# All raw expert weights in their own buffers, query copies without a wait, and weight loads issued in one go

## The chip, the cores and the metric

The kernel runs on all eight cores of one Trainium2 chip, four on each die. Every core does the same work on four of the 32 sequences, with its own copy of the weights in memory, and the cores do not talk to each other. The metric is the device time of the slowest core, in microseconds (us); lower is better.

A core has TensorE (PE: matrix products, with PEld for its weight loads), VectorE (DVE), ScalarE (ACT), GpSimd (POOL) and SyncE (SP), which here only issues the DMAs. The engines run their own instruction streams in order and wait for each other through semaphores.

## The reference, cut to what matters

Each core holds 4 sequences of 128 tokens with 128 features. Four residual blocks follow one another, each behind a layer normalisation:

```
x = x + attn_topk(ln(x), ctx)      # stage A: 1 head, softmax over the 32 largest of 128 scores
x = x + ffn_hinge(ln(x))           # stage B: 64 units, 16 hinges each
x = x + cross_attn(ln(x), ctx)     # stage C: own layer norm, 16 heads of 64, gate tanh(0.5)
x = x + moe(ln(x))                 # stage D: 8 experts 128 -> 512 -> 128, the best 2 of 8 by gate

h  = gelu(einsum('btd,edh->bteh', x, W1) + b1)
eo = einsum('bteh,ehd->bted', h, W2) + b2
out = einsum('bte,bted->btd', g, eo)
```

The expert weights are 8 x (128 x 512) + 8 x (512 x 128) numbers of 32 bits. Their products are made in float16 in two parts: each weight is split into a high part and a remainder.

## The kernel before

**Stages.** The stages overlap on the engines. Stage A's scores, masks and values come first. While VectorE looks for the 32 largest scores, TensorE makes keys and values of stage C (`fill(0)` to `fill(15)`: eight products with `wk`, L359, and eight with `wv`, L362) and ScalarE copies them to `kT` and `vC` (L699). Stage B follows, then the third normalisation, whose result VectorE writes to `xn` (L911), TensorE transposes (L343) and ScalarE copies with scale and bias (L783).

**Queries of stage C.** TensorE makes them in eight chunks for the first two sequences (`queries`, L470) and in four pairs for the other two (`queries_1`, L480). Two PSUM banks take turns, so that chunk c waits for the copy of chunk c - 2. The copies into `qT` are made by VectorE for chunks 0, 1, 6 and 7 (`copy_q0`, L1056), by ScalarE for chunks 2 to 5 (`copy_q`, L802), and by VectorE for the pairs (`copy_q1`, L1060). Then, for each of 16 groups of four heads: scores (L501), their maxima (`maxima`, L1037), exponentials on ScalarE (L810), reciprocal of the sums (L1045), the multiplication by it on GpSimd (L330), the transposes (`turn_p`, L512), a copy on VectorE (`copy_p`, L1052) and the product with the values (L526).

**Expert weights.** SyncE loads each expert in two transfers of 256 KB (L248, L249). GpSimd splits it with six operations (`split_expert`, L289 to L298): two scalings in place, two high parts, two remainders; each expert done raises `e_split` by one. The raw weights of experts 0, 1 and 2 lie in `qT`, in parts that the queries fill later; those of experts 3 to 7 lie in `w1raw` and `w2raw`. GpSimd splits expert 0 in stage A, experts 1 and 2 behind stage B's bias, expert 3 behind the third normalisation, and experts 4 to 7 after the last multiplication of stage C.

**What sets the order.** All instruction streams are written out by hand, in program order per engine. Three things belong to the place of the change. VectorE waits in front of its first query copy until `e_split` is 4 (`E // 2`), then until it is 3 (`IN_QT`); ScalarE waits in front of chunk 2's copy until it is 3. SyncE holds the loads back five times: until `a_p` is 2 (two heads' masked weights) before expert 0 and `wv`; until `x_a` is 2 before expert 1; until `xn_ok` is 8 before expert 2 and `wq`; until `b_r` is 5 before experts 3 and 4; until `b_g` is 1 before experts 5 to 7, `wo` and `b2e`.

Of the kernel before, what the change touches and what calls it, by code (L numbers as in the profile page):

```python
# [26 lines left out]
P = 128  # L27
B = 32
J = B // CORES
# [4 lines left out]
JP = J // 2  # L34
# [4 lines left out]
PE_H = INNER - DVE_H  # L39
UNITS = 2 * J  # L40
E, HID = 8, 512
# [37 lines left out]
def build(nc, t, out):  # L79
    with ExitStack() as ctx:  # L80
        def sb(name, shape, dt=F32):
            return ctx.enter_context(nc.sbuf_tensor(name, shape, dt))

        def sem(name):
            return ctx.enter_context(nc.semaphore(name))

        def blk(a, j, n=1):
            return a[:, P * j:P * (j + n)]
# [10 lines left out]
        wv = sb("wv_sb", [P, CH * P])  # L99
        wo = sb("wo_sb", [P, CH, P])  # L100
        qT = sb("qT", [P, CH, N])
        IN_QT = 3
        w1raw = sb("w1raw", [P, E - IN_QT, HID])
        w2raw = sb("w2raw", [P, E - IN_QT, HID])
        raw = [(qT[:, e, :], qT[:, e + IN_QT, :]) if e < IN_QT else (w1raw[:, e - IN_QT, :], w2raw[:, e - IN_QT, :])
               for e in range(E)]
        ident = blk(wa, A_ID)

        stats = sb("stats", [P, J, 6])
# [74 lines left out]
        def bank(b):  # L184
            return ps[:, b, :]

        def pair(a, p):
# [16 lines left out]
        ld_e = [sem(f"ld_e{e}") for e in range(E)]  # L204
# [4 lines left out]
        var_ok, std_ok, xn_ok, turned, xT_ok = map(sem, ("var_ok", "std_ok", "xn_ok", "turned", "xT_ok"))  # L209
# [3 lines left out]
        a_max, a_neg, a_exp, a_p, a_t, a_tc, a_o, x_a = map(sem, ("a_max", "a_neg", "a_exp", "a_p", "a_t", "a_tc", "a_o", "x_a"))  # L213

        b_c1, b_diag, b_s, b_r, b_mac, b_g, b_o, bias_b, x_b = map(sem, (
            "b_c1", "b_diag", "b_s", "b_r", "b_mac", "b_g", "b_o", "bias_b", "x_b"))
# [5 lines left out]
        e_split, d_hi, d_lo, d_x32, d_lg, d_lgs, d_gap, d_tanh, d_gate, d_gt, d_gtc, d_b2, d_b2a = map(sem, (  # L222
            "e_split", "d_hi", "d_lo", "d_x32", "d_lg", "d_lgs", "d_gap", "d_tanh", "d_gate", "d_gt", "d_gtc", "d_b2",
            "d_b2a"))
# [3 lines left out]

            return blk(bank(L1[0] if s == STEPS - 1 and i else L2[s % 2]), i)

        E_A, E_B, E_C = 1, IN_QT, IN_QT + 1
        NF = CH + 2 * J
        NORM_D = 3

# [3 lines left out]
        @block.sync  # L238
        def _(sp):
            sp.dma_start(x[:, :], t["x"]).then_inc(ld_x, 16)  # L240
            sp.dma_start(wa[:, :], t["wa"]).then_inc(ld_wa, 16)
            sp.dma_start(ctxT[:, :], t["ctxT"]).then_inc(ld_ctx, 16)
            sp.dma_start(cols[:, :], t["cols"]).then_inc(ld_cols, 16)
            sp.dma_start(rows[:, :], t["rows"]).then_inc(ld_rows, 16)
            sp.dma_start(wk[:, :], t["wk"]).then_inc(ld_wk, 16)

            def load_expert(e):
                sp.dma_start(raw[e][0], t["w1"][e]).then_inc(ld_e[e], 16)  # L248
                sp.dma_start(raw[e][1], t["w2"][e]).then_inc(ld_e[e], 16)  # L249

            sp.wait_ge(a_p, JP)
            load_expert(0)
            sp.dma_start(wv[:, :], t["wv"]).then_inc(ld_wv, 16)
            sp.wait_ge(x_a, JP)
            load_expert(1)
            sp.wait_ge(xn_ok, 2 * J)
            load_expert(2)
            sp.dma_start(wq[:, :], t["wq"]).then_inc(ld_wq, 16)
            sp.wait_ge(b_r, PE_H // 2)
            load_expert(3)  # L260
            load_expert(4)
            sp.wait_ge(b_g, 1)
            for e in range(5, E):
                load_expert(e)
            sp.dma_start(wo[:, :, :], t["wo"]).then_inc(ld_wo, 16)
            sp.dma_start(b2e[:, :], t["b2e"]).then_inc(ld_b2e, 16)
            for j in range(J):

                sp.wait_ge(d_comb, JP * (E * (j // JP) + E - 1) + j % JP + 1)
                sp.dma_start(out[:, P * j:P * (j + 1)], blk(acc, j)).then_inc(stored, 16)  # L270
            sp.wait_ge(stored, 16 * J)


        @block.gpsimd
        def _(pool):
            own = Own(pool, pool_own)
            pool.memset(eps[:, 0:1], LN_EPS)
            pool.memset(eps[:, 1:2], LN_EPS * LN_EPS).then_inc(eps_ok, 1)
            pool.wait_ge(ld_wa, 16)
            pool.wait_ge(ld_cols, 16)  # L280
            pool.tensor_tensor(diag[:, :, :], ident.unsqueeze(1).to_broadcast([P, PE_H, P]),
                               cols[:, C_W2:C_W2 + PE_H].unsqueeze(2).to_broadcast([P, PE_H, P]),
                               ALU.mult).then_inc(b_diag, 1)


            def split_expert(e):
                w1, w2 = raw[e]
                pool.wait_ge(ld_e[e], 32)
                one = own.did(pool.tensor_scalar(w1, w1, float(W1SCALE), 0.0, ALU.mult, ALU.add))  # L289
                two = own.did(pool.tensor_scalar(w2, w2, float(W2SCALE), 0.0, ALU.mult, ALU.add))  # L290
                own.after(one)
                three = own.did(pool.tensor_scalar(w1hi[:, e, :], w1, 1.0, 0.0, ALU.mult, ALU.add))
                own.after(two)
                four = own.did(pool.tensor_scalar(w2hi[:, e, :], w2, 1.0, 0.0, ALU.mult, ALU.add))
                own.after(three)
                pool.tensor_tensor(w1lo[:, e, :], w1, w1hi[:, e, :], ALU.subtract)
                own.after(four)
                pool.tensor_tensor(w2lo[:, e, :], w2, w2hi[:, e, :], ALU.subtract).then_inc(e_split, 1)  # L298

            def add_bias(bias, normed, mark):  # L300

                pool.wait_ge(xn_ok, normed)
                xv = x[:, :].rearrange("p (j d) -> p j d", j=J)
                pool.tensor_tensor(xv, xv, bias.unsqueeze(1).to_broadcast([P, J, P]), ALU.add).then_inc(mark, 1)

            pool.wait_ge(ld_rows, 16)
            pool.wait_ge(a_wvo, 1)
            own.did(pool.tensor_tensor(boA[:, :], blk(wvo, 1), blk(rows, R_BO), ALU.add))
            own.after()
            add_bias(boA[:, :], J, bias_a)  # L310
            for e in range(E_A):
                split_expert(e)

            add_bias(blk(rows, R_BOUT), 2 * J, bias_b)
            for e in range(E_A, E_B):
                split_expert(e)
            pool.wait_ge(tg_ok, 1)
            own.did(pool.tensor_scalar(boC[:, :], blk(rows, R_BC), tgate[:, 0:1], 0.0, ALU.mult, ALU.add))

            pool.wait_ge(xn_ok, 3 * J)  # L320
            for e in range(E_B, E_C):
                split_expert(e)
            for u in range(2 * UNITS):
                if u == 4:
                    own.after()
                    add_bias(boC[:, :], 3 * J, bias_c)

                pool.wait_ge(c_rec, u + 1)
                pv = pr[:, u % 4, :].rearrange("p (a n) -> p a n", n=P)
                pool.tensor_tensor(pv, pv, prec[:, u % 4, :].unsqueeze(2).to_broadcast([P, 4, P]),  # L330
                                   ALU.mult).then_inc(c_norm, 1)
            for e in range(E_C, E):
                split_expert(e)
# [351 lines left out]
        def _(act):  # L685
# [109 lines left out]


            def copy_q(c):
                if c == 2:

                    act.wait_ge(e_split, IN_QT)  # L800
                act.wait_ge(q_mm, c + 1)
                act.activation(qT[:, c, 0:HALF], bank(FILL[c % 2])[:, 0:HALF], ACT.Copy, scale=-SCALE_C).then_inc(q_copy, 1)  # L802

# [23 lines left out]
            for c in range(2, CH - 2):  # L827
                copy_q(c)
                if c == 3:
                    copy_x_c(1)  # L830
# [50 lines left out]
        def _(dve):  # L881
# [116 lines left out]
            for k in range(DVE_H):  # L998
# [3 lines left out]
                w2 = cols[:, C_W2 + h:C_W2 + h + 1]  # L1002
# [51 lines left out]
            def copy_q0(c):  # L1054
                dve.wait_ge(q_mm, c + 1)
                dve.tensor_scalar(qT[:, c, 0:HALF], bank(FILL[c % 2])[:, 0:HALF], -SCALE_C, None, ALU.mult).then_inc(q_copy0, 1)  # L1056
# [46 lines left out]
                    next(steps, None)  # L1103


            dve.wait_ge(e_split, E // 2)
            dve.wait_ge(e_split, IN_QT)
            copy_q0(0)
            copy_q0(1)
            maxima(0)  # L1110
# [215 lines left out]
```

## Time and profile before

| | |
|---|---|
| median of 3 runs | 149.12 us (148.98 to 160.44) |
| the profiled execution | 149.53 us |
| its slowest core | core 6, span 147.8 us |
| PE busy | 125.9 us (85%) |
| DVE busy | 104.4 us (71%) |
| ACT busy | 102.0 us (69%) |
| POOL busy | 65.8 us (45%) |
| bytes moved by DMA | 8.07 MB, mean 55 GB/s |

The span runs from a core's first to its last instruction; the execution's own time is longer by what lies around it. The busy shares are means over stages in which different engines set the pace. PE is busiest, yet it is idle in the middle of the kernel: two of the page's 40 slices (40.7 to 48.0 us) show it at 4 and 2 tenths, and its granted clock stands at 7, 5 and 8 tenths from 44.3 to 55.4 us, while all but one of the other slices show a clock of 9 tenths or more.

### The profile page before, as it was taken

The numbers are of one execution on the slowest core, as the hardware profiler recorded it, in microseconds if no ns is written. First come the engines' busy times: TensorE is split into PE (matmuls) and PEld (weight loads), VectorE is DVE, ScalarE is ACT, GpSimd is POOL, SyncE is SP. The second block draws the span as 40 slices with busy tenths as digits, with TensorE's granted clock in tenths as the row PEclk, the third lists the DMA queues.
The fourth block names the chain that finished last, engine by engine and source line by source line (L and its number), as shares of the span: only waits on it lengthen the run. The fifth ranks groups of instructions, "written<-read, shape, count | busy, mean of one in ns | idle before, by whom it ended". The sixth has DMA issues, their size and how long they took to land.

```text
span 147.8 us, 3217 instructions; the slowest of 8 cores (144.4 to 147.8 us)
## 1 busy us (share of the span) xinstructions
PE 125.9 (85%) x1136; PEld 97.1 (66%) x1136; DVE 104.4 (71%) x308; ACT 102.0 (69%) x290; POOL 65.8 (45%) x76
## 2 busy tenths in 40 slices
PE   0199989979942999999999779997949999999993
PEld 0067444456322668778878668986838899989993
DVE  0776995495722059955777998599999997776584
ACT  4147997594660548478877478899771898997960
POOL 0060419699365005763543348999998000000000
PEclk9999999999997589999999999999995999999999
DMA  4940295267992000000000000000000000100001
GB/s 107 238 150 0 42 232 154 59 232 209 234 328 82 0 0 0 0 7 0 7 2 0 0 4 0 0 4 0 0 0 4 2 0 4 36 4 2 0 4 36
DMA packets 4208, 8.07 MB, mean 55 GB/s; under 512 B 600, under 2 KB 1120, under 8 KB 4192
## 3 DMA queue, kind: packets, MB, share of 16 engines
q1 hardware_dynamic: 4192, 7.86, 18.9%
q8 instruction: 9, 0.15, 0.4%
q14 instruction: 7, 0.06, 0.1%
HBM read 7.60 MB, written 0.26 MB: 53 GB/s over the span
## 4 chain that ended last, share of the span: by engine, by line
PE 54%; DVE 18%; ACT 12%; issue 5%; DMA 4%; POOL 4%; SPq 1%; DVEq 0%
ACT pr L810 5%; PE ps L591 4%; PE ps L593 4%; PE ps L592 4%; DMA ctxT_sb<-ctxT 4%; PE ps L501 4%; PE ps L547 4%; PE ps L548 3%; PE ps L549 3%; PE ps L443 3%; PE ps L470 3%; PE ps L362 3%; PE ps L542 3%; DVE kT L1182 3%; PE ps L480 3%
## 5 line engine op out<-in xcount | busy, mean ns | idle before, releaser
L810 ACT ACTIVATE pr<-ps,nmax 128x128 f32<-128x128 f32 x64 | 22.7, 378 | 10.6 <-DVE nmax L1037 10.6
L330 POOL TENSOR_TENSOR pr<-pr,prec 128x512 f32<-128x512 f32 x16 | 16.7, 1042 | 26.0 <-DVE prec L1045 25.9
L859 ACT ACTIVATE kT<-ps,cols_sb 128x256 f32<-128x256 f32 x44 | 17.5, 475 | 5.8 <-PE ps L549 5.5
L591 PE MATMUL ps<-w2hi,kT 128*128 128x128 f16 x88 | 16.0, 224 | 3.1 <-DVE vA L1198 2.1
L547 PE MATMUL ps<-xhi,w1hi 128*128 128x256 f16 x64 | 17.9, 279 | 0.0
L548 PE MATMUL ps<-xlo,w1hi 128*128 128x256 f16 x64 | 17.9, 279 | 0.0
L549 PE MATMUL ps<-xhi,w1lo 128*128 128x256 f16 x64 | 17.7, 277 | 0.0
L593 PE MATMUL ps<-w2hi,kT 128*128 128x128 f16 x88 | 16.1, 225 | 0.0
L592 PE MATMUL ps<-w2lo,kT 128*128 128x128 f16 x88 | 16.1, 225 | 0.0
L1182 DVE TENSOR_TENSOR kT<-kT 128x1024 f16<-128x1024 f32 x10 | 12.7, 1269 | 4.0 <-ACT kT L873 3.9
L1037 DVE TENSOR_REDUCE nmax<-ps 128x4 f32<-128x512 f32 x16 | 10.6, 680 | 6.2 <-PE ps L501 6.2
L810 ACT ACTIVATION_READ_ACCUMULATOR pr<-ps,nmax 128x1 f32 x64 | 13.9, 216 | 0.0
L873 ACT ACTIVATE kT<-kT 128x1024 f16<-128x1024 f32 x11 | 11.6, 1054 | 0.9 <-ACT kT L859 0.4
L512 PE MATMUL ps<-wa_sb,pr 128*128 128x128 f32 x64 | 10.3, 283 | 2.3 <-POOL pr L330 2.3
L591 PEld LDWEIGHTS ps<-w2hi,kT 128*128 128x128 f16 x88 | 8.9, 101 | 4.2 <-ACT vC L873 2.3
L1052 DVE COPY pts<-ps 128x512 f32<-128x512 f32 x16 | 10.8, 678 | 0.4 <-PE ps L512 0.3
L470 PE MATMUL ps<-x,wq_sb 128*128 128x256 f32 x16 | 6.5, 548 | 4.6 <-DVE qT L1056 4.6
L501 PE MATMUL ps<-kT,qT 64*128 64x128 f32 x128 | 10.2, 304 | 0.0
L512 PEld LDWEIGHTS ps<-wa_sb,pr 128*128 128x128 f32 x64 | 6.9, 140 | 4.7 <-POOL pr L330 3.8
L501 PEld LDWEIGHTS ps<-kT,qT 64*128 64x128 f32 x128 | 8.6, 204 | 2.2 <-issue 2.2
L343 PE MATMUL ps<-wa_sb,xn 128*128 128x128 f32 x16 | 4.0, 329 | 6.4 <-DMA wa_sb<-wa 6.2
L1198 DVE SCALAR_TENSOR_TENSOR vA<-ps,gw,vA 128x128 f32<-128x128 f32 x28 | 8.5, 343 | 0.7 <-PE ps L593 0.7
(151 smaller groups left out, 347.4 us busy)
## 6 DMA issues: line engine op xcount, KB each, us to landing
qT<-w SPq DMA_DIRECT2D x6, 256.0 KB, 3.1
w1raw<-w SPq DMA_DIRECT2D x5, 256.0 KB, 4.7
w2raw<-w SPq DMA_DIRECT2D x5, 256.0 KB, 5.6
wk_sb<-wk SPq DMA_DIRECT2D x1, 512.0 KB, 7.4
wv_sb<-wv SPq DMA_DIRECT2D x1, 512.0 KB, 5.5
wq_sb<-wq SPq DMA_DIRECT2D x1, 512.0 KB, 4.4
wo_sb<-wo SPq DMA_DIRECT2D x1, 512.0 KB, 7.4
wa_sb<-wa SPq DMA_DIRECT2D x1, 384.0 KB, 4.9
```

Source lines behind the costliest of these rows:

```text
L330: pool.tensor_tensor(pv, pv, prec[:, u % 4, :].unsqueeze(2).to_broadcast([P, 4, P]), ALU.mult).then_inc(c_norm, 1)
L501: ins = pe.matmul(blk(bank(2 * (n % 2) + e), a), qT[r, 4 * g + a, P * j:P * (j + 1)], kT[r, 4 * g + a, P * j:P * (j + 1)], start=True, sto ...
L512: ins = pe.transpose(blk(bank(PT[u % 2]), a), blk(pr[:, u % 4, :], a), ident)
L547: pe.matmul(dst, wh, ah, start=True, stop=False)
L548: pe.matmul(dst, wh, al, start=False, stop=False)
L549: return pe.matmul(dst, wl, ah, start=False, stop=True)
L591: pe.matmul(result(s, i), hh, w2hi[:, e, w], start=(c == 0), stop=False)
L592: pe.matmul(result(s, i), hh, w2lo[:, e, w], start=False, stop=False)
L593: ins = pe.matmul(result(s, i), hl, w2hi[:, e, w], start=False, stop=(c == HC - 1))
L810: ins = act.activation(blk(pr[:, u % 4, :], a), blk(bank(u % 4), a), ACT.Exp, scale=-1.0, bias=nmax[:, u % 4, a:a + 1], accum_out=psums[:, ...
L859: act.activation(hid[s % 3][:, c, :], bank(L1[c])[:, 0:HALF], ACT.Gelu, scale=1.0 / W1SCALE, bias=cols[:, C_MB1 + k:C_MB1 + k + 1]).then_i ...
L1182: dve.tensor_tensor(hlo[s % 3], hid[s % 3], hhi[s % 3], ALU.subtract).then_inc(d_hlo, 1)
```

## The change

Two buffers now hold the raw weights of all eight experts, and `qT` holds queries only. With that the two waits for `e_split` in front of VectorE's first query copy are gone, and the one in front of ScalarE's copy of chunk 2. SyncE waits once, for `a_p`, and then issues every load; `wo` now stands ahead of experts 6 and 7. The indices at which GpSimd's splits stand in its stream (1, 3, 4) are the same as before. What is computed does not change.

```diff
@@ -99,11 +99,8 @@
         qT = sb("qT", [P, CH, N])
-        IN_QT = 3
-        w1raw = sb("w1raw", [P, E - IN_QT, HID])
-        w2raw = sb("w2raw", [P, E - IN_QT, HID])
-        raw = [(qT[:, e, :], qT[:, e + IN_QT, :]) if e < IN_QT else (w1raw[:, e - IN_QT, :], w2raw[:, e - IN_QT, :])
-               for e in range(E)]
+        w1raw = sb("w1raw", [P, E, HID])
+        w2raw = sb("w2raw", [P, E, HID])
@@ -245,24 +242,20 @@
             sp.wait_ge(a_p, JP)
             load_expert(0)
             sp.dma_start(wv[:, :], t["wv"]).then_inc(ld_wv, 16)
-            sp.wait_ge(x_a, JP)
-            load_expert(1)
-            sp.wait_ge(xn_ok, 2 * J)
-            load_expert(2)
+            for e in range(1, 3):
+                load_expert(e)
             sp.dma_start(wq[:, :], t["wq"]).then_inc(ld_wq, 16)
-            sp.wait_ge(b_r, PE_H // 2)
-            load_expert(3)
-            load_expert(4)
-            sp.wait_ge(b_g, 1)
-            for e in range(5, E):
+            for e in range(3, 6):
                 load_expert(e)
             sp.dma_start(wo[:, :, :], t["wo"]).then_inc(ld_wo, 16)
+            for e in range(6, E):
+                load_expert(e)
             sp.dma_start(b2e[:, :], t["b2e"]).then_inc(ld_b2e, 16)
@@ -795,9 +788,6 @@
             def copy_q(c):
-                if c == 2:
-
-                    act.wait_ge(e_split, IN_QT)
                 act.wait_ge(q_mm, c + 1)
@@ -1103,8 +1093,6 @@
-            dve.wait_ge(e_split, E // 2)
-            dve.wait_ge(e_split, IN_QT)
             copy_q0(0)
             copy_q0(1)
             maxima(0)
```

VectorE's stream at its first query copies, before:

```order
84 L911 TENSOR_SCALAR xn<-x_res,mv,rstd 128x128 [waits dve_own,turned,var_ok]
85 L911 TENSOR_SCALAR xn<-x_res,mv,rstd 128x128
86 L1056 TENSOR_SCALAR qT<-ps 128x256 [waits q_mm,e_split]
87 L1056 TENSOR_SCALAR qT<-ps 128x256 [waits q_mm]
88 L1037 TENSOR_REDUCE nmax<-ps 128x4 [waits c_s]
```

And with the change:

```order
84 L901 TENSOR_SCALAR xn<-x_res,mv,rstd 128x128 [waits dve_own,turned,var_ok]
85 L901 TENSOR_SCALAR xn<-x_res,mv,rstd 128x128
86 L1046 TENSOR_SCALAR qT<-ps 128x256 [waits q_mm] x2
87 L1027 TENSOR_REDUCE nmax<-ps 128x4 [waits c_s]
88 L1046 TENSOR_SCALAR qT<-ps 128x256 [waits q_mm]
```

The order is the same; the first copy no longer waits for `e_split`, only for its product.

SyncE's stream of loads behind its first six, before (names in brackets are the semaphores waited for; `qT` is the place of experts 0 to 2):

```order
7 L248 DMA qT<-w 128x512 [waits a_p]
8 L249 DMA qT<-w 128x512
9 L253 DMA wv_sb<-wv 128x1024
10 L248 DMA qT<-w 128x512 [waits x_a]
11 L249 DMA qT<-w 128x512
12 L248 DMA qT<-w 128x512 [waits xn_ok]
13 L249 DMA qT<-w 128x512
14 L258 DMA wq_sb<-wq 128x1024
15 L248 DMA w1raw<-w 128x512 [waits b_r]
```

And with the change:

```order
7 L245 DMA w1raw<-w 128x512 [waits a_p]
8 L246 DMA w2raw<-w 128x512
9 L250 DMA wv_sb<-wv 128x1024
10 L245 DMA w1raw<-w 128x512
11 L246 DMA w2raw<-w 128x512
12 L245 DMA w1raw<-w 128x512
13 L246 DMA w2raw<-w 128x512
14 L253 DMA wq_sb<-wq 128x1024
15 L245 DMA w1raw<-w 128x512
```

The transfers up to `wq` keep their order; the waits between them are gone.

## Rows read from the trace of the kernel before

**Rows 1.** The cores: span and mean granted TensorE clock.

```profile
core 5: 146.9 us, clock 0.988
core 6: 147.8 us, clock 0.965
```

**Rows 2.** The waits, core 6: waiting engine, tile, line, releaser: us, times, longest.

```profile
DVE qT L1056 <- POOL w2lo L298: 4.7, 1, 4.7
PE ps L470 <- DVE qT L1056: 4.6, 1, 4.6
```

**Rows 3.** The chain of waits, core 6, 40 to 54 us: start, us, what.

```profile
41.22 0.61 DVE xn L911 x2
...
41.90 0.62 POOL w1raw L289
...
46.53 0.43 DVE qT L1056
```

**Rows 4.** The timeline, core 6, 42 to 57 us: start, us, engine, line, operation [idle before].

```profile
42.02 0.38 PE L343 MATMUL ps<-wa_sb,xn 128*128 128x128 f32 x2
42.74 0.20 ACT L688 ACTIVATE scrap<-eps 128x1 f32<-128x1 f32 x1
47.01 3.83 PE L470 MATMUL ps<-x,wq_sb 128*128 128x256 f32 x8 [4.61 <-DVE qT L1056]
50.77 2.08 PE L501 MATMUL ps<-kT,qT 64*128 64x128 f32 x16
52.88 0.69 DVE L1037 TENSOR_REDUCE nmax<-ps 128x4 f32<-128x512 f32 x1 [5.59 <-PE ps L501]
54.23 1.10 PE L480 MATMUL ps<-x,wq_sb 128*128 128x256 f32 x4 [0.17 <-DVE qT L1056]
55.26 1.16 PE L501 MATMUL ps<-kT,qT 64*128 64x128 f32 x16
55.98 0.17 DVE L1045 RECIPROCAL prec<-psums 128x4 f32<-128x4 f32 x1
56.45 0.69 DVE L1037 TENSOR_REDUCE nmax<-ps 128x4 f32<-128x512 f32 x1 [0.31 <-PE ps L501]
```

**Rows 5.** Windows, core 6: busy PE, PEld, DVE, ACT, POOL, PEclk, DMA share, GB/s.

```profile
50.00:52.00 2.00, 2.00 (x13) 1.35 (x13) 0.00 (x0) 0.77 (x2) 0.00 (x0) 0.50 0.00 0
...
54.00:56.00 2.00, 1.82 (x17) 1.42 (x18) 1.64 (x5) 2.00 (x13) 0.00 (x0) 1.00 0.00 0
```

**Rows 6.** The timeline of VectorE on core 5: first query copy and first maxima.

```profile
46.88 0.75 DVE L1056 TENSOR_SCALAR qT<-ps 128x256 f32<-128x256 f32 x2 [4.71 <-POOL w2lo L298]
...
52.19 0.69 DVE L1037 TENSOR_REDUCE nmax<-ps 128x4 f32<-128x512 f32 x1 [4.55 <-PE ps L501]
```

**Rows 7.** Loads, core 6: timeline, DMA from 32 to 47 us, us to landing.

```profile
16.60 0.33 SPq L248 DMA_DIRECT2D qT<-w  x1
17.45 0.43 SPq L253 DMA_DIRECT2D wv_sb<-wv  x1
24.14 1.98 PE L362 MATMUL ps<-wv_sb,ctxT_sb 128*128 128x512 f32 x4
...
DMA packets 1611, 3.17 MB, mean 211 GB/s; under 512 B 193, under 2 KB 201, under 8 KB 1610
...
wv_sb<-wv SPq DMA_DIRECT2D x1, 512.0 KB, 5.5
wo_sb<-wo SPq DMA_DIRECT2D x1, 512.0 KB, 7.4
```

**Rows 8.** The timeline, core 6: VectorE and GpSimd side by side.

```profile
25.14 1.35 DVE L911 TENSOR_SCALAR xn<-x_res,mv,rstd 128x128 f32<-128x128 f32 x2
...
59.00 0.66 DVE L1060 TENSOR_SCALAR qT<-ps 128x512 f32<-128x512 f32 x1
59.16 1.04 POOL L330 TENSOR_TENSOR pr<-pr,prec 128x512 f32<-128x512 f32 x1 [0.81 <-DVE prec L1045]
...
107.20 1.66 POOL L289 TENSOR_SCALAR w1raw<-w1raw 128x512 f32<-128x512 f32 x1
```

More of the change, by code:

```diff
@@ L229, in result @@
             return blk(bank(L1[0] if s == STEPS - 1 and i else L2[s % 2]), i)
-        E_A, E_B, E_C = 1, IN_QT, IN_QT + 1
+        E_A, E_B, E_C = 1, 3, 4
         NF = CH + 2 * J
@@ L247, in load_expert @@
             def load_expert(e):
-                sp.dma_start(raw[e][0], t["w1"][e]).then_inc(ld_e[e], 16)
-                sp.dma_start(raw[e][1], t["w2"][e]).then_inc(ld_e[e], 16)
+                sp.dma_start(w1raw[:, e, :], t["w1"][e]).then_inc(ld_e[e], 16)
+                sp.dma_start(w2raw[:, e, :], t["w2"][e]).then_inc(ld_e[e], 16)
             sp.wait_ge(a_p, JP)
@@ L286, in split_expert @@
             def split_expert(e):
-                w1, w2 = raw[e]
+                w1, w2 = w1raw[:, e, :], w2raw[:, e, :]
                 pool.wait_ge(ld_e[e], 32)
```

## The prediction

> **What bounds the kernel now.** I read the cores first: the span of the slowest core is the time, and it is core 6 with 147.8 us, core 5 close behind with 146.9 [rows 1]. The profiled execution took 149.53 us, so 1.7 us lie around the span; the median of the three runs is 149.12, 0.4 below it. Then the waits of core 6: VectorE stood 4.7 us in front of its first query copy (L1056) until GpSimd had written `w2lo`, and in the same stretch TensorE stood 4.6 us in front of the query products (L470) until that copy was there [rows 2]. The other seven cores show the same pair of waits.
>
> The chain of waits tells what hangs together. `xn` of the third normalisation ends at 41.83; from there the chain runs through the six GpSimd operations that split expert 3 (41.90 to 46.51) and goes back to VectorE's copy at 46.53 [rows 3]. No data flow from that split into the copy: in the code it is only the `wait_ge(e_split, E // 2)` in front of it. ScalarE is not what is late there: its exponential table is in by 42.94 and it then waits for TensorE [rows 4].
>
> The second thing to see is the clock. TensorE's granted clock is 0.50 (1.2 GHz) from 50 to 52 us, behind the idle stretch, and back at 1.00 (2.4 GHz) from 54 [rows 5]. The same work at either level: eight matmuls of L470 span 3.83 us, four of L480 at full clock 1.10; sixteen of L501 take 2.08 and 1.16 [rows 4]. So the wait costs more than its own length.
>
> **The change, part by part.** *The two waits of VectorE go, with ScalarE's third.* The first copy can start when VectorE is done with `xn` and its product is there. The products of chunks 0 and 1 lie ahead of the transposes at 42.02, so `xn` decides: 41.83 + 0.04 = 41.87 instead of 46.53, that is 4.66 earlier.
>
> From there to VectorE's first `maxima` (L1037) it takes 52.88 - 46.53 = 6.35 us now [rows 3, 4]. At full clock I build it up: TensorE is free of the transposes at 42.40; four pairs of query matmuls (chunks 2 to 5) at 1.10 / 2 = 0.55 each end at 44.60; the scores start, and `maxima` follows 56.45 - 55.26 = 1.19 later [rows 4], at 45.79. The copies between fit: ScalarE's first follows its product (42.95) and is done at about 43.4, its second at 43.9; the fifth chunk needs the second only at 44.05. So the stretch takes 3.92 us, and `maxima` comes 7.1 us earlier on core 6. Of these, 2.4 us are clock that is not lost. That the clock stays up is a choice: the idle time on TensorE in that stretch shrinks from 4.6 us to gaps of 0.2 us or so. If it fell all the same, only the 4.66 would be gained.
>
> *The rest of the program follows that instant.* On core 6 from `maxima` to the end it is 147.8 - 52.88 = 94.9 us, on core 5 146.9 - 52.19 = 94.7 [rows 1, 6]. Nothing behind it is tied to another clock: weights are long there, so it moves as a block. Core 5 had regained its clock earlier (5.31 us from copy to `maxima`, [rows 6]) and gains 4.66 + (5.31 - 3.92) = 6.05: its new end is 140.85. Core 6's is 140.7. Core 5 becomes the slowest, and the span falls by 147.8 - 140.85 = 6.95.
>
> *What hid in the wait.* Splitting expert 3 is still done, at the same time, now beside the copies. GpSimd next owes the normalisation of the first head group; its reciprocal is there at 55.98 now [rows 4], 7.09 earlier at 48.9, and the split is over at 46.5: a margin of 2.4 us. The split's cover is the first scores and exponentials; if it were gone, the normalisation would be late next, and the transposes of `turn_p(0)` behind it. Do the two slow each other? The nearest rows: L1060, a VectorE copy out of PSUM like these, takes 0.66 us beside GpSimd's multiplication, and that takes 1.04, the mean of all sixteen [rows 8]. I count nothing. The bound above is six GpSimd operations stretched by 1.04 us each (1.66 instead of 0.62, [rows 8]), 6.2 us.
>
> *The loads go up.* Three expert loads no longer land in `qT`, and SyncE no longer stops four times; behind the first expert and `wv` it issues all the rest at once. From 16.60 on these are sixteen expert loads of 256 KB and `wv`, `wq` and `wo` of 512 KB, 5.77 MB. Issuing costs SyncE 0.43 us each and nobody waits for SyncE. No load arrives later than it is needed by itself: even at the 211 GB/s at which the backlog of 32 to 47 us moved [rows 7], `wq` (2.62 MB with all that is ahead of it) is in by 16.6 + 12.4 = 29 and the products need it shortly before 42; expert 3 by 16.6 + 14.9 = 31.5, needed at 41.9. The one that can suffer is `wv`. It is issued at 17.45, lands 5.5 us later at 22.95, and its first user starts at 24.14, its weights loaded 0.4 before that [rows 7]: 0.8 us to spare. Ends for the cost: 0 when what stands behind it in the queue leaves it alone, and 1.1 us when it takes the 7.4 us that `wo`, as large and with five experts ahead of it, took (24.85 against 23.75). Another transfer's landing matters through GpSimd: when expert 0 lands sets when its split runs, and the split beside `xn` made that pair 1.35 us long instead of 0.60 on core 6 [rows 3, 8]. A shifted landing may take away or add such a stall: -0.5 to +0.7 us. I take 0 for both, since `wv` had the same work ahead of it before.
>
> Sum: 149.53 - 6.95 = 142.6 us; on the median's footing 142.2. I say **142.4 us**.
>
> *A rule against it.* The rows say that transfers under a backlog land in 5.5 to 7.4 us [rows 7]. The Trainium skill, HBM Reference, section "Latency", puts an access at 0.2 us on average and 2 us at high load. All cores are now loading without a break when `wv` is under way; by that rule, an estimate from the page, `wv` lands 1.8 us later, 1.0 beyond its spare time, and the sum would be 143.6. By the rows as I took them it is 142.6.
>
> **The rivals.**
> - *The clock is not given back, or only on some cores.* Gain 4.7 on the core that decides: 144.8. For it: TensorE's busy share stays partial while chunks wait for copies. Against it: the same alternation of products and copies runs at 1.00 from 54 us on [rows 5]. 0.12.
> - *The backlog delays `wv`,* the mechanism of the rule above with its price from rows: 1.1 us late, perhaps with a stall of `xn` of 0.7 behind it: 143.7 to 144.4. For it: on SyncE's one queue `wv` has now 4.7 MB behind it. Against: what lies behind comes after it in the queue. 0.10.
> - *GpSimd takes over as the bound.* Split and copies block each other as in the last stage: the split ends at 46.5 + 6.2 = 52.7, 3.8 after the reciprocal, and the gain is 3.1: 146.4. Against: the copies read PSUM, and L1060's row shows no stretch. The Trainium skill, SBUF — State Buffer, section "Who interferes with whom", says that a VectorE instruction with at most one SBUF input, outside its two-port modes, leaves GpSimd alone; by that rule, the trace agrees. 0.04.
> - *Another wait is the real one,* so that the copy cannot start although the counter is gone: no change, 149.5. Against: at 41.9 all that it reads and writes is ready. 0.03.
> - *Slower.* The chip serves the queued transfers in equal shares, not in order. Then `wv`, twice as large as the others, ends with the whole 5.77 MB: 27.3 us at 211 GB/s, at 43.9, 20.2 us after its user wants to load it: 142.6 + 20 = 163. It decides once `wv` lands 7 us past its spare time, at 30.7 or later. Against: `wo`, twice as large too, landed 7.4 us after its issue with ten transfers ahead; in equal shares the first of those would have been as late, and `wv` itself came in order behind expert 0. 0.03.
>
> **How the numbers follow.** The forecast has 0.68, its own range 141.2 to 143.5. To that I add the first two rivals (0.22), up to 144.8 and a little for a backlog that costs both; below, a lost stall of `xn` (0.5) and 1 us for cores whose spans scatter: **140.8 to 145.6**. Left out are 0.10 of other cases and the tails. 2% of 149.12, what a measurement can tell from no change, is 3.0 us: the line lies at 146.1. Faster: 0.68 + 0.12 + 0.10 = 0.90; within 2%: 0.07; slower: 0.03.
>
> **What would show it.** Right: no wait of the first query copy for `w2lo`; the copy within 0.1 us of the end of `xn`; granted clock 1.00 throughout 42 to 54 us; the first `maxima` some 3.9 us behind the copy, the first normalisation waiting for its reciprocal and not the reverse; the tail still 94.7 to 94.9 us. Wrong: idle TensorE before L362 (at 24 us, `wv`), a low clock after 42 us, GpSimd's split longer than 4.6 us, or a first `xn` of the second normalisation that starts later than 25.1 on core 6.

## The result, and the profile after

| | before | after |
|---|---|---|
| median of the runs | 149.44 us (four runs, 148.98 to 160.44) | 142.33 us (four runs, 141.99 to 142.46) |
| profiled execution | 149.53 us, slowest core 6 with 147.8 | 142.37 us, slowest core 3 with 140.5 |

The ratio is 0.953, with a 95% interval of 0.949 to 0.957: 7.0 us less. Now and then all cores of a die run an execution at a lower granted clock and take longer, as in the 160.44 us here; such executions are in the medians and left out of the ratios, here and below. The forecast was 142.4 us.

The spans of the cores in the profiled execution after, to be held against [rows 1]:

```profile
core 0: 140.4 us, clock 1.000
...
core 3: 140.5 us, clock 0.988
core 4: 140.0 us, clock 1.000
core 5: 139.9 us, clock 0.988
...
core 7: 140.4 us, clock 1.000
```

Now the stretch of the change on core 3, in order of time (start and duration in us, engine, line, operation, output and inputs with their shapes, how many; in brackets the idle time before it and what ended it). The lines answer to [rows 3, 4]; L901 is the old L911, L1046 the old L1056, L1027 the old L1037.

```profile
41.34 0.60 DVE L901 TENSOR_SCALAR xn<-x_res,mv,rstd 128x128 f32<-128x128 f32 x2
41.86 0.91 DVE L1046 TENSOR_SCALAR qT<-ps 128x256 f32<-128x256 f32 x2
42.02 0.62 POOL L282 TENSOR_SCALAR w1raw<-w1raw 128x512 f32<-128x512 f32 x1 [3.80 <-DVE xn L901]
42.36 2.33 PE L463 MATMUL ps<-x,wq_sb 128*128 128x256 f32 x8
...
44.62 1.16 PE L494 MATMUL ps<-kT,qT 64*128 64x128 f32 x16
...
45.47 1.15 POOL L291 TENSOR_TENSOR w2lo<-w2raw,w2hi 128x512 f16<-128x512 f32 x1
45.81 0.69 DVE L1027 TENSOR_REDUCE nmax<-ps 128x4 f32<-128x512 f32 x1 [3.05 <-PE ps L494]
...
49.01 2.13 POOL L323 TENSOR_TENSOR pr<-pr,prec 128x512 f32<-128x512 f32 x2 [2.39 <-DVE prec L1035]
```

The copy starts 0.08 us before the recorded end of `xn` (the records overlap by that much); GpSimd's split of expert 3 runs from 42.02 to 46.62 beside the copies instead of in front of them. `maxima` follows the first copy by 3.95 us, where it took 6.35 on core 6 before.

The clock, from the windows of the same core (window, span, then for PE, PEld, DVE, ACT and POOL the busy time with the number of instructions, the granted clock, the DMA share, GB/s):

```profile
42.00:44.00 2.00, 2.00 (x10) 1.11 (x9) 0.70 (x2) 1.88 (x5) 1.98 (x4) 1.00 0.00 0
44.00:46.00 2.00, 2.00 (x20) 1.55 (x20) 0.19 (x1) 1.06 (x3) 2.00 (x3) 1.00 0.00 0
```

TensorE is busy throughout both windows and stays at 1.00 (2.4 GHz); before, 50 to 52 us had shown 0.50 [rows 5].

### The profile page after: what moved, and what is told of

Same layout as the page of the kernel before. It is cut to its first block, busy times and chain, and to the rows that moved or that the text cites. A ratio compares the mean times of both kernels' runs of the same rounds, so it can differ in the third digit from the quotient of the medians.

```text
span 140.5 us, 3215 instructions; the slowest of 8 cores (138.7 to 140.5 us)
## 1 busy us (share of the span) xinstructions
PE 123.2 (88%) x1136; PEld 94.9 (68%) x1136; DVE 104.5 (74%) x308; ACT 102.2 (73%) x290; POOL 65.8 (47%) x76
## 4 chain that ended last, share of the span: by engine, by line
PE 53%; DVE 21%; ACT 12%; issue 6%; DMA 4%; POOL 1%; SPq 1%; DVEq 0%
ACT pr L800 5%; DMA ctxT_sb<-ctxT 4%; PE ps L584 4%; PE ps L355 4%; PE ps L585 4%; PE ps L586 4%; DVE kT L1170 4%; PE ps L436 3%; PE ps L540 3%; PE ps L494 3%; PE ps L542 3%; PE ps L541 3%; PE ps L535 3%; PE ps L473 3%; PE ps L505 3%
## 5 line engine op out<-in xcount | busy, mean ns | idle before, releaser
L584 PE MATMUL ps<-w2hi,kT 128*128 128x128 f16 x88 | 15.5, 220 | 3.1 <-DVE vA L1186 2.1
L586 PE MATMUL ps<-w2hi,kT 128*128 128x128 f16 x88 | 15.6, 221 | 0.0
L585 PE MATMUL ps<-w2lo,kT 128*128 128x128 f16 x88 | 15.5, 221 | 0.0
L1027 DVE TENSOR_REDUCE nmax<-ps 128x4 f32<-128x512 f32 x16 | 10.6, 681 | 3.7 <-PE ps L494 3.7
L291 POOL TENSOR_TENSOR w2lo<-w2raw,w2hi 128x512 f16<-128x512 f32 x8 | 10.4, 1296 | 0.0
L289 POOL TENSOR_TENSOR w1lo<-w1raw,w1hi 128x512 f16<-128x512 f32 x8 | 10.2, 1276 | 0.0
L282 POOL TENSOR_SCALAR w1raw<-w1raw 128x512 f32<-128x512 f32 x8 | 6.0, 750 | 8.6 <-DMA w2raw<-w 4.8
L494 PE MATMUL ps<-kT,qT 64*128 64x128 f32 x128 | 9.3, 285 | 0.0
```

The lines of the kernel that those rows point to most:

```text
L494: ins = pe.matmul(blk(bank(2 * (n % 2) + e), a), qT[r, 4 * g + a, P * j:P * (j + 1)], kT[r, 4 * g + a, P * j:P * (j + 1)], start=True, sto ...
L584: pe.matmul(result(s, i), hh, w2hi[:, e, w], start=(c == 0), stop=False)
L585: pe.matmul(result(s, i), hh, w2lo[:, e, w], start=False, stop=False)
L586: ins = pe.matmul(result(s, i), hl, w2hi[:, e, w], start=False, stop=(c == HC - 1))
```

## The experiments

In the table, *wait* is what VectorE waits in front of its first query copy, *copy to maxima* the time from there to L1027, *stretch* the time from stage A's second pair of residual sums, ahead of the second normalisation, to the third `xn` of the third normalisation (the time in which GpSimd, loads and TensorE's values meet; 17.14 us where nothing is late), *tail* the time from `maxima` to the end of the span. These four are over the eight cores of the profiled execution. Each ratio is to the kernel before as run on the same chip as the variant; its median there was 148.77 us for *one wait away*, *waits back*, *loads held back* and the nine filling products, 148.97 for *after, again*, *busy gap, 5* and the next two versions, and 148.60 for the last two. Differences between the groups are therefore read from the ratios.

| kernel | median us | ratio (95% interval) | wait | copy to maxima | stretch, mean | tail |
|---|---|---|---|---|---|---|
| before | 149.44 | 1 | 4.71 | 5.03-6.35 | 17.28 | 94.6-94.9 |
| after | 142.33 | 0.953 (0.949-0.957) | 0 | 3.95-3.96 | 17.48 | 94.6-94.7 |
| after, again | 142.65 | 0.958 (0.954-0.962) | 0 | 3.95-3.96 | 17.50 | 94.6-94.8 |
| one wait away | 142.13 | 0.956 (0.951-0.960) | 0 | 3.95-3.96 | 17.18 | 94.7-94.8 |
| waits back | 149.19 | 1.002 (0.999-1.006) | 4.71 | 5.00-6.30 | 17.58 | 94.7-94.8 |
| loads held back | 142.06 | 0.954 (0.950-0.959) | 0 | 3.95-3.97 | 17.26 | 94.7-94.8 |
| busy gap, 5 | 146.93 | 0.987 (0.982-0.991) | 4.71-4.72 | 3.96-3.97 | 17.28 | 94.6-94.8 |

### Is it the wait of VectorE alone?

From the kernel before, one line less; the raw weights stay in `qT`, the other waits and the loads as they were.

```diff
-            dve.wait_ge(e_split, E // 2)
             dve.wait_ge(e_split, IN_QT)
```

> The kernel before with one line taken out, VectorE's wait for e_split 4 (E // 2). The wait for e_split 3, ScalarE's wait, the buffers in qT and all holds of the loads stay. My theory (only the wait for the fourth split costs, and the clock that falls behind it): e_split is 3 at 37.8 us on core 6, so the first query copy starts at the end of xn, 4.66 us earlier, at full clock: span of the slowest core 140 to 141, time 142.0 to 142.5, equal to the changed kernel or 0.2 better because wv has nothing queued behind it. Rival 1 (the separate buffers matter: the copies cannot run next to the split while qT holds raw weights, or other waits take over): 144 to 149. Rival 2 (the free loads bring part of the gain): this kernel stays 0.5 us or more behind 142.33.

Measured: 142.13 us, ratio 0.956. On core 3, in order of time:

```profile
41.03 0.60 DVE L911 TENSOR_SCALAR xn<-x_res,mv,rstd 128x128 f32<-128x128 f32 x2
41.55 0.91 DVE L1056 TENSOR_SCALAR qT<-ps 128x256 f32<-128x256 f32 x2
...
45.50 0.69 DVE L1037 TENSOR_REDUCE nmax<-ps 128x4 f32<-128x512 f32 x1 [3.05 <-PE ps L501]
```

The same picture as after, 3.95 us from copy to `maxima`. The ratio is that of the whole change within the intervals, so the gain sits in this line: the counter stood at 4 where the buffers need 3 (experts 0, 1 and 2 are those that lie in `qT`). The second wait, for 3, ends long before and costs nothing; the buffers of their own, ScalarE's wait and the loads in one go add nothing to it that these intervals show.

From the other side, the changed kernel with the waits put back, which no buffer needs there:

```diff
+            dve.wait_ge(e_split, E // 2)
+            dve.wait_ge(e_split, 3)
             copy_q0(0)
```

> The changed kernel with both waits of VectorE for e_split (4 and 3) put back; own buffers and loads in one go stay. My theory: the wait is 4.7 us again, TensorE's granted clock falls to 0.50 behind it and the first maxima comes 5 to 6.4 us after the copy; time 149.2 to 149.8, within 0.3 of the kernel before, plus some tenths if the backlog behind wv costs anything. Rival (buffers or loads bring some of the 7 us): below 148.5.

Measured: 149.19 us, ratio 1.002: no gain. Core 4 shows the old picture (order of time, then one window of it):

```profile
46.59 0.76 DVE L1046 TENSOR_SCALAR qT<-ps 128x256 f32<-128x256 f32 x2 [4.71 <-POOL w2lo L291]
52.89 0.69 DVE L1027 TENSOR_REDUCE nmax<-ps 128x4 f32<-128x512 f32 x1 [5.54 <-PE ps L494]
```

```profile
48.00:50.00 2.00, 2.00 (x6) 1.23 (x5) 0.00 (x0) 1.20 (x3) 0.00 (x0) 0.50 0.00 0
```

Wait, slow clock and, on this core, 6.30 us from copy to `maxima` are all back. Rest of the change in place, nothing gained: the rival by which another wait is the real one falls.

### How much of it is the clock?

The wait explains 4.7 of 7.0 us. To price the clock by itself, the kernel before keeps its wait, and TensorE computes products that nobody reads in the idle stretch. First nine of them:

```diff
+            for _ in range(9):
+                pe.matmul(bank(3), blk(wk, 0), ctxT[:, :], start=True, stop=True)
             queries(range(2, CH - 2))
```

> The kernel before with nine matmuls of 128x512 (key weights by context, into PSUM bank 3, whose content nobody reads) put on TensorE between the last transpose of the third normalisation and the third query chunk, where it sits idle for 4.6 us. At full clock they take about 9 x 0.43 = 3.9 us, so they end before VectorE's first query copy and delay nothing. This separates the clock from the wait: all waits stay. My theory: granted clock 1.00 through 42 to 54 us, copy to first maxima 3.9 instead of 5.0 to 6.4 us, time 149.4 - (1.1 to 2.4) = 147.0 to 148.0. Rival (the 2.4 us behind the wait are not the clock but the order of copies and products): no change, 149.2 to 149.8.

Measured: 150.16 us, ratio 1.010. The filling was too long. On core 7:

```profile
41.97 7.89 PE L639 MATMUL ps<-ctxT_sb,wk_sb 128*128 128x512 f32 x18
46.27 0.76 DVE L1058 TENSOR_SCALAR qT<-ps 128x256 f32<-128x256 f32 x2 [4.71 <-POOL w2lo L298]
...
49.70 2.26 PE L470 MATMUL ps<-x,wq_sb 128*128 128x256 f32 x8
53.08 0.69 DVE L1039 TENSOR_REDUCE nmax<-ps 128x4 f32<-128x512 f32 x1 [6.06 <-PE ps L501]
```

Each of the nine runs as two instructions of about 0.44 us, 7.89 in all, and the last ends 3 us after the copy that TensorE should have been ready for, so that copy to `maxima` takes 6.8 us on every core. My expectation, one instruction of 0.43 us each, priced them at half; of the clock the run says only that eight query products span 2.26 us at full clock, where [rows 4] have 3.83. With five:

> The kernel before with five extra matmuls of 128x512 in TensorE's gap (nobody reads their result) instead of nine. Nine took 7.89 us, not the 3.9 I had worked out (each runs as two passes of 0.43 us), so they outlasted the wait. Five take 4.3 to 4.4 us, from 42.0 to 46.3, and end before the first query copy is done at 46.7. All waits stay. My theory (1.1 to 2.4 us behind the wait are the clock): copy to first maxima 3.9 to 4.0 us on every core, third xn to copy still 4.7, slowest core at 145.3 to 146.2, time 146.8 to 147.6. Rival (not the clock): copy to maxima 5.0 to 6.4, time 149.

Measured: 146.93 us, ratio 0.987 (0.982 to 0.991). Core 3, in order of time, and a window of it:

```profile
42.13 4.46 PE L639 MATMUL ps<-ctxT_sb,wk_sb 128*128 128x512 f32 x10
46.42 0.76 DVE L1058 TENSOR_SCALAR qT<-ps 128x256 f32<-128x256 f32 x2 [4.71 <-POOL w2lo L298]
46.90 2.36 PE L470 MATMUL ps<-x,wq_sb 128*128 128x256 f32 x8 [0.31 <-DVE qT L1058]
50.38 0.69 DVE L1039 TENSOR_REDUCE nmax<-ps 128x4 f32<-128x512 f32 x1 [3.21 <-PE ps L501]
```

```profile
48.00:50.00 2.00, 1.90 (x19) 1.47 (x20) 0.00 (x0) 1.63 (x5) 0.00 (x0) 1.00 0.00 0
```

The wait of 4.71 us is untouched and the clock is 1.00. From copy to `maxima` it takes 3.96 us, as it does after the change, and on all eight cores within 0.01. The median falls by 148.97 - 146.93 = 2.0 us. So the gain is the wait (4.7) and the clock (about 2). Their sum, 6.7, lies within 0.5 us of the gains of the changed kernel by its two ratios (7.0, and 6.3 when run again), which is within what their intervals allow.

### What do the loads in one go cost?

The changed kernel, with the four later waits of SyncE and the old place of `wo` put back:

```diff
-            for e in range(1, 3):
-                load_expert(e)
+            sp.wait_ge(x_a, JP)
+            load_expert(1)
+            sp.wait_ge(xn_ok, 2 * J)
+            load_expert(2)
             sp.dma_start(wq[:, :], t["wq"]).then_inc(ld_wq, 16)
-            for e in range(3, 6):
+            sp.wait_ge(b_r, PE_H // 2)
+            load_expert(3)
+            load_expert(4)
+            sp.wait_ge(b_g, 1)
+            for e in range(5, E):
                 load_expert(e)
             sp.dma_start(wo[:, :, :], t["wo"]).then_inc(ld_wo, 16)
-            for e in range(6, E):
-                load_expert(e)
```

> The changed kernel with SyncE's four later waits (x_a, xn_ok, b_r, b_g) and the old order of wo put back; no wait for e_split in front of the query copies. This measures what the loads in one go cost by themselves. In the changed kernel wv landed 5.5 to 7.3 us after its issue (4.7 to 6.3 before), and from x_res L961 to the third xn the cores took 17.14 to 17.93 us where 17.14 is the floor; before 17.14 to 17.68. My theory (a backlog behind wv costs some tenths on most cores): 141.9 to 142.3, 0.1 to 0.4 below the changed kernel, wv landing in 4.7 to 6.3. Rival (the loads cost nothing): 142.3, the same stretch on each core. Rival (early loads help): above 142.6.

The changed kernel once more, on the chip of the versions that follow:

> The changed kernel once more, on the same chip as the two variants below. 142.3, ratio to the kernel before 0.953 to 0.956. From x_res L961 to the third xn 17.13 to 17.9 us by core, mean above 17.3.

and the changed kernel with `wv` ahead of SyncE's wait, so that it is in before the backlog begins:

```diff
             sp.dma_start(wk[:, :], t["wk"]).then_inc(ld_wk, 16)
+            sp.dma_start(wv[:, :], t["wv"]).then_inc(ld_wv, 16)
...
             load_expert(0)
-            sp.dma_start(wv[:, :], t["wv"]).then_inc(ld_wv, 16)
```

> The changed kernel with wv loaded right behind wk, ahead of SyncE's one wait; the rest as it is. My theory (the load backlog costs 0.2 to 0.8 us per core, through wv landing late and through expert 0's split beside the second xn): wv is there by about 14 us, so no product waits for it; expert 0 lands about as before or 0.5 earlier, which leaves fewer stalls of xn. Stretch L961 to third xn 17.13 to 17.3 on nearly all cores, time 0.2 to 0.6 below the changed kernel: 141.7 to 142.1. Rival (wv was never in the way): same time within 0.1.

Measured: 142.06, 142.65 and 142.20 us. The intervals overlap, so the times don't tell the three apart. The traces do, since they give eight cores each. The mean stretch is 17.48 and 17.50 us in the two runs of the changed kernel (17.58 with the waits back), 17.26 with the loads held back (17.18 and 17.28 with one wait away and before) and 17.16 with `wv` early: the backlog costs a core 0.2 to 0.3 us on average. Its way is `wv`, for with `wv` early the backlog is still there and the loss is gone. It landed 5.5 to 7.3 us after its issue in the changed kernel, 4.7 to 6.3 before; the cores where it took about 6.9 or more and no `xn` was stretched have a stretch of 17.35 or more. The worst is core 4 of the second run (18.17, a loss of 1.0); its view of `wv` has:

```profile
DMA to landing us min/median/max: 7.5/7.5/7.5
```

Whether the delay arises in SyncE's queue or from the other cores' traffic, no run separates.

A second loss in the stretch is GpSimd's. Expert 0's split can meet the second normalisation, as here on core 4 of the changed kernel:

```profile
23.54 1.16 POOL L289 TENSOR_TENSOR w1lo<-w1raw,w1hi 128x512 f16<-128x512 f32 x1
24.54 1.60 DVE L901 TENSOR_SCALAR xn<-x_res,mv,rstd 128x128 f32<-128x128 f32 x2
24.65 1.16 POOL L291 TENSOR_TENSOR w2lo<-w2raw,w2hi 128x512 f16<-128x512 f32 x1
...
26.36 0.60 DVE L901 TENSOR_SCALAR xn<-x_res,mv,rstd 128x128 f32<-128x128 f32 x2
```

The pair that meets the split takes 1.60 us, the next 0.60. The backlog is not shown to cause this: with the loads held back such pairs took up to 1.43 us, and before the change up to 1.35.

### Can expert 3's split move ahead of the normalisation?

It waits for `xn`, which it doesn't read; GpSimd stands idle for 3.8 us in front of it. The kernel with `wv` early, without that wait, and with expert 4 moved up from the end of stage C too:

```diff
-        E_A, E_B, E_C = 1, 3, 4
+        E_A, E_B, E_C = 1, 3, 5
...
-            pool.wait_ge(xn_ok, 3 * J)
             for e in range(E_B, E_C):
```

> v1 and in it GpSimd's order changed: it no longer waits for the third xn before it splits expert 3, and splits expert 4 right behind it, in the 9 us that it used to stand before the first multiplication of stage C (E_C = 5). That became possible because the weights are there by 35 us. GpSimd would work from 37.8 to 47.4, 1.5 us before the first reciprocal. Gain expected: stage D starts its four splits with three, so VectorE's small operations are stretched for 4.6 to 5.7 us less: 1 to 3 us. Cost expected: the third xn (SBUF to SBUF) may be stretched beside the split by 0.5 to 1.2 us. Sum 140 to 142. Rival (the tail of 94.7 us is not set by GpSimd's presence): 142 to 143, slower than v1 by the stretched xn.

Measured: 148.35 us, ratio 0.997 (0.995 to 1.000): nearly all of the gain is gone. Core 7, in order of time:

```profile
37.99 0.61 POOL L282 TENSOR_SCALAR w1raw<-w1raw 128x512 f32<-128x512 f32 x1
...
38.83 8.64 DVE L900 TENSOR_SCALAR xn<-x_res,mv,rstd 128x128 f32<-128x128 f32 x2
...
45.98 1.14 POOL L291 TENSOR_TENSOR w2lo<-w2raw,w2hi 128x512 f16<-128x512 f32 x1
47.27 0.73 PE L335 MATMUL ps<-wa_sb,xn 128*128 128x128 f32 x2 [7.78 <-DVE xn L900]
```

VectorE's first pair of `xn`, 0.60 us alone, takes 8.64 (I had expected 0.5 to 1.2 us of stretching): it starts beside the second of GpSimd's twelve gapless operations and ends when the last is over. Seven cores show the same, with 8.42 to 8.64 us. Core 0 does not:

```profile
37.54 1.40 DVE L900 TENSOR_SCALAR xn<-x_res,mv,rstd 128x128 f32<-128x128 f32 x2
37.65 0.63 POOL L285 TENSOR_SCALAR w1hi<-w1raw 128x512 f16<-128x512 f32 x1
...
40.45 1.31 DVE L900 TENSOR_SCALAR xn<-x_res,mv,rstd 128x128 f32<-128x128 f32 x2
```

There the two pairs took 1.40 and 1.31 us and the span is 137.2, against 144.3 to 146.5 on the others. That span says what there is to gain if the normalisation is kept clear.

So the split was cut in pieces. All loads run without a wait; expert 1's four operations with one input each are done before stage B's bias, its two subtractions and expert 2 after; expert 3's four before the wait for the third normalisation, its two subtractions and expert 4 behind it; experts 5 to 7 after stage C as before.

```diff
+            later = pieces(3)
+            split(later, 4)
             pool.wait_ge(xn_ok, 3 * J)
-            for e in range(E_B, E_C):
-                split_expert(e)
+            split(later, 2)
+            split(pieces(4), 6)
```

> All loads issued without any wait (wv behind wk), and GpSimd's splits cut into pieces so that none runs while VectorE writes xn: expert 0 whole from about 17.4 to 22.0, expert 1's four single-input operations to 24.4, its two subtractions behind stage B's bias, expert 3's four first ones until 37.9, its subtractions behind the third xn (41.9 to 44.2), expert 4 from 44.2 to 48.8. The run before (v3) showed both ends: a first xn of the third normalisation that took 8.64 us, until GpSimd's twelve operations in a row were over, and a tail of 91.6 us in place of 94.7 with one split less in stage D. My theory (GpSimd's stream of operations without a gap keeps VectorE's xn out for its whole length; with the pieces placed around it, it costs nothing): both xn at 0.60 us on all cores, tail 91.6, first multiplication of stage C on time; time 138.5 to 139.5. Rival 1 (v3's loss came from elsewhere, such as the loads): xn or the copies late again, above 142. Rival 2 (early loads delay ctx or wk): the first xn of all later, 140 to 141.

Measured: 138.92 us, ratio 0.934 (0.929 to 0.940). Core 1:

```profile
37.20 0.63 POOL L289 TENSOR_SCALAR w2hi<-w2raw 128x512 f16<-128x512 f32 x1
38.85 0.60 DVE L918 TENSOR_SCALAR xn<-x_res,mv,rstd 128x128 f32<-128x128 f32 x2
41.81 1.16 POOL L292 TENSOR_TENSOR w1lo<-w1raw,w1hi 128x512 f16<-128x512 f32 x1 [3.98 <-DVE xn L918]
...
48.79 2.12 POOL L336 TENSOR_TENSOR pr<-pr,prec 128x512 f32<-128x512 f32 x2 [0.15 <-DVE prec L1052]
```

Every `xn` takes 0.60 now, the stretch is 17.14 us on all cores, and the first multiplication waits 0.15 us for its reciprocal: behind `xn` GpSimd now has eight operations instead of six, and these two use up the 2.4 us of margin that it had. The tail fell from 94.6 to 91.6 us, since stage D has one split less beside it.

The last step puts a piece of the splits of experts 5 and 6 behind each multiplication of stage C, from the fifth on, where GpSimd waits for reciprocals:

```diff
-        FROM = 16
+        FROM = 4
...
                 if u >= FROM:
                     split(more[done // 6], 1)
                     done += 1
```

> v4, and GpSimd does one piece of the splits of experts 5 and 6 behind each multiplication of stage C from the fifth on (12 pieces); only expert 7 is left for stage D. GpSimd stands 0.8 to 1.3 us between two multiplications; a piece takes 0.62 (8 of them) or 1.16 us (4 of them). Expected if the pieces fit: tail shorter by up to 2 x 3.1 less the delays in stage C (4 x 0.3 and some): 134 to 137. Rival (the multiplications lie on the chain of stage C, so each piece that outlasts its gap delays a group, and VectorE's own small operations there are stretched): 138 to 141, no better than v4.

Measured: 137.17 us (136.75 to 137.71), ratio 0.924 (0.920 to 0.929), tail 90.1 to 90.3. This version beats both kernels; by the ratios (0.924 against 0.953 and 0.958) it is 4.3 to 5.0 us faster than the changed one. Yet the 134 to 137 us that I had expected were just missed: against the version in pieces the tail fell by 1.4 us, not by the up to 6.2 less 1.2 and some for delays. On core 3 the last multiplication of stage C ends 38.4 us behind `maxima`, where it took 37.4, so 1.0 us of what stage D saves is paid there. On core 3, pieces and multiplications alternate:

```profile
60.92 0.62 POOL L286 TENSOR_SCALAR w1hi<-w1raw 128x512 f16<-128x512 f32 x1
61.89 1.04 POOL L336 TENSOR_TENSOR pr<-pr,prec 128x512 f32<-128x512 f32 x1 [0.35 <-DVE prec L1052]
...
65.28 1.16 POOL L292 TENSOR_TENSOR w1lo<-w1raw,w1hi 128x512 f16<-128x512 f32 x1
66.40 1.04 POOL L336 TENSOR_TENSOR pr<-pr,prec 128x512 f32<-128x512 f32 x1
```

What the tail lost shows in the groups of VectorE on core 3, 80 to 118 us (count, busy us and mean ns, idle before). The changed kernel:

```profile
L1229 DVE TENSOR_TENSOR gm<-gm,g 128x16 f32<-128x16 f32 x2 | 1.1, 591 | 0.0
L1081 DVE TENSOR_TENSOR newt<-newt 128x2 f32<-128x2 f32 x3 | 2.7, 910 | 0.1
```

and the last version:

```profile
L1246 DVE TENSOR_TENSOR gm<-gm,g 128x16 f32<-128x16 f32 x4 | 0.5, 172 | 0.1
L1098 DVE TENSOR_TENSOR newt<-newt 128x2 f32<-128x2 f32 x3 | 0.5, 158 | 0.1
```

These are steps of the last normalisation and of the gates, with two inputs on 2 or 16 numbers per partition. Beside the splits they take 591 and 910 ns, clear of them 172 and 158. TensorE's waits from 55 to 135 us in the changed kernel (who waited for whom: us in total, times, longest) have in their second line what fits as the consequence:

```profile
PE ps L505 <- POOL pr L323: 2.3, 5, 0.8
PE ps L584 <- DVE vA L1186: 2.1, 1, 2.1
```

With the pieces of expert 4 moved that wait is 0.9 us long, and in the last version it is not there. The rest of the tail's gain I have not traced.

## Why the prediction held, and where it was off

**The wait.** Predicted: the copy 4.66 us earlier, within 0.1 us of the end of `xn`. Measured: 0.08 us before that end, no wait. The single deleted line reaches the time of the whole change, and the wait put back takes all of it away, so the cause is shown.

**The clock and the rebuilt stretch.** Predicted 3.92 us from copy to `maxima`, measured 3.95 to 3.96 on every core. The first two copies took 0.91 us together instead of 0.75, since the second now waits for its product; nothing came later for it. That the clock would stay up was called a choice, priced at up to 2.4 us; five filling products at an unchanged wait give 2.0 on the median. The core that decided the time before was one of the three with the longest clock loss (6.35 us from copy to `maxima` against 5.03 on the least), which is why the prediction went core by core.

**The tail.** Predicted 94.7 to 94.9 us, measured 94.6 to 94.7.

**GpSimd.** Predicted a margin of 2.4 us between split and reciprocal, measured 2.39; the split's operations kept their 0.62 and 1.15 us beside copies out of PSUM. The rival in which GpSimd becomes the bound falls.

**The loads: the term of the sum that was mis-sized.** The prediction took 0, with bounds of 1.1 us for `wv` and of -0.5 to +0.7 for the meeting with `xn`. Measured: 0.2 us on average over the eight cores, by `wv`, and 1.0 on the worst core of the second run. The argument for 0 was that what stands behind `wv` leaves it alone; it doesn't: with the same work ahead of it, `wv` lands 6.5 and 6.7 us after its issue on the mean of the eight cores in the two runs, against 5.5 before and 5.7 with the loads held back. The spare time of 0.8 us covers about half of the cores. The cores with the latest `wv` (5 in the first run, 4 in the second) were not the slowest, so the forecast of the time was hardly touched. The slowest, core 3, had its `wv` after 5.6 us and lost 0.66 in the stretch to an `xn` pair of 1.44 us beside the split, about what core 6 had lost before (0.54). The Trainium skill, HBM Reference, section "Latency", puts an access at 2 us at high load, and the prediction's estimate from it had `wv` 1.8 us late and the time at 143.6. The traces do not bear out that size: the latest `wv` of the two runs landed after 7.3 and 7.5 us, 1.0 and 1.2 more than the latest before (6.3), and the time was 142.33.

**The slowest core.** The prediction named core 5 with 140.85 us. It came out at 139.9, and core 3 was the slowest with 140.5. Core 6, forecast at 140.7, came out at 138.7. Which core is the slowest differs from execution to execution (3, 1, 1 and 0 in the four of the changed kernel), so this step took a property of one execution for one of the core. The total held because the maximum over eight scattered cores lay close to what the one core gave; that much of it is luck.

**The sum.** 142.6 us on the profiled execution's footing, 142.37 measured there. The wait's 4.7 us were given back on all cores, but the cores of before lost between 1.1 and 2.4 us by the clock; adding it up core by core made the fall 6.95 us where core 6 alone would have given 7.1.

## What to carry to other kernels

Ask of each wait on a counter which data it guards, and count how far the counter must have come for that: here 4 stood where 3 is enough, and the profile of a program whose real dependencies are met 4.7 us earlier shows nothing but "waits for `w2lo`". Price such a wait twice if TensorE idles behind it, for its length and for the clock that it costs in the work behind it. And place GpSimd's long elementwise runs where VectorE reads PSUM or waits, not where it works from one part of SBUF to another: the two last versions, which do this and leave fewer splits for the last stage, are by the ratios 2.8 to 3.5 and 4.3 to 5.0 us faster than the change alone.

## What the runs showed of the hardware

VectorE's `xn`, which reads and writes SBUF, was kept out not for one operation of GpSimd but for the rest of a gapless run: 8.64 us on core 7, from beside the second of twelve operations to the end of the last, and 8.42 to 8.64 on seven of eight cores. The Trainium skill, SBUF — State Buffer, section "Who interferes with whom", says of VectorE instructions in a two-port mode, which it allows for `tensor_scalar`, that whichever of the two engines issues first gets the shared ports for the whole instruction and the other is blocked. The block is there, but in this trace the loser waited for eleven instructions, not one, and in this case the measured numbers decide. On core 0 the same pair got through in 1.40 us; what distinguishes it I don't know. A single operation does it too: on core 5 with `wv` early, a GpSimd operation of 2.32 us that started 0.09 us ahead of a pair of `xn` of the first normalisation held it to 2.57 us. Operations of VectorE on 2 numbers per partition were stretched from 158 to a mean of 910 ns next to the same splits.

A float32 product of 128 x 512 ran as two instructions of 0.44 us each. A stall of 4.6 us on TensorE cost about 2 us more in the work behind it, which shows 0.50 in the granted clock; five products that nobody reads gave them back.
